# Sliding-window attention heads: one product per value tile for two query tiles

## The chip, the cores and the metric

One core of a Trainium2 chip runs the whole program in one launch. The metric is the device time in microseconds; of several runs the median is given. The five engines work from queues of their own and wait for each other through semaphores: the tensor engine (PE, with its weight loads PEld shown apart), the vector engine (DVE), the scalar engine (ACT), GpSimd (POOL) and the sync engine (SP), which issues the transfers.

## The reference

The reference is a model of four layers over 1024 tokens of 256 features; every layer normalises x and adds an attention-like branch and a feed-forward branch to it. The change lies in the attention of layer 1, which has 16 heads of 128 features, rotary positions and a window of 128 keys:

```python
valid = (k_pos > q_pos - WINDOW) & (k_pos <= q_pos)
attn = jnp.einsum('bhqd,bhkd->bhqk', q, k) * scale
attn = jax.nn.softmax(jnp.where(valid, attn, neg), axis=-1)
out = jnp.einsum('bhqk,bhkd->bhqd', attn, v)
return out.transpose(0, 2, 1, 3).reshape(Bsz, Ln, NUM_HEADS * HEAD_DIM) @ wo
```

A query sees itself and the 127 tokens before it. In tiles of 128 tokens, the queries of tile t need the keys and values of tile t and of tile t - 1, and no others; tile 0 needs only itself.

## The kernel before, in words

Everything stays on the chip between layers, with the 1024 tokens in NT = 8 tiles of 128. Layer 1 is a loop over heads, two heads an iteration (an even head, c = 0, and an odd one, c = 1), then some heads written out. Heads 0 to 13 all run the tensor engine's list `head` (L877). The last two have lists of their own, which are mixed with the mixture-of-experts branch and with the preparation of later layers (head 14 from L1013, head 15 from L1067).

A head works in four groups g of two tiles each:

- `scores` (L816) writes the scores of a group into bank 2 or 3; the vector engine finds the row maxima (`row_max`, L1875), and the scalar engine takes exponentials (`exponentials`, L1424, line L1428).
- `turn_probs` (L833, line L844) turns the probabilities of a group on the tensor engine into bank 4 or 5; the scalar engine copies them to the buffer pT1 (`keep_pT`, L1391, lines L1394, L1395, L1397) and counts `pT_ready`. In pT1 the blocks of 128 columns stand in the order tile 0 previous, tile 0 own, tile 1 previous, tile 1 own, and so on: block 2t holds the probabilities of the queries of tile t for the keys of tile t - 1, block 2t + 1 those for the keys of tile t.
- `weigh_values` (L847) forms the head's output, features by tokens, in banks 6 (groups 0 and 1) and 7 (groups 2 and 3). For each query tile it runs a product with the values of the tile before (L859) and one with its own values (L860), 128 columns each; tile 0 has only the second. That makes 15 products a head, 3 in group 0 and 4 in each other group. Each product is two matmul instructions in the trace, with two weight loads. It is called "values 0" to "values 3" below.
- When values 1 and values 3 are done, the scalar engine copies their bank (`keep_oT`, L1399, line L1401) and the vector engine forms the rounding rest (`rest_of_oT`, L1889); `project_out` (L864) multiplies with wo in three parts (`split_product`, L629, lines L633 to L635), and the vector engine adds the result to x (`add_head`, L1902).

All engines run in the order in which their lists were written. The tensor engine's list in a head is: the first two projections of the next head's keys and queries, scores of groups 2 and 3, turn 0, turn 1, projection 2, values 0, turn 2, projection 3, values 1, turn 3, values 2, values 3, then (odd heads) the first quarter of the next pair's value projection, scores of groups 0 and 1 of the next head, and `project_out` (in odd heads with the other three quarters of the value projection between its parts). The scalar engine's list (L1431) is: exponentials 0 and 1, copies of projections 0 and 1 (`keep_raw`, L1403, line L1408), exponentials 2, `keep_pT` 0 and 1, exponentials 3, rounding of wo (L1422) and, in even heads, of wv (L1383), copy of projection 2, `keep_pT` 2, copy of projection 3, `keep_oT` of bank 6, `keep_pT` 3, `keep_oT` of bank 7, rounding of the next wqk (L1414) and, in odd heads, three copies of value projections (L1388). `weigh_values` waits at its start for the `keep_pT` of its own group (L850).

Of the kernel before, what the change touches and what calls it, by code (L numbers as in the profile page):

```python
# [18 lines left out]
P = 128  # L19
T, D = 1024, 256  # L20
NT = T // P
# [3 lines left out]
TPB = BW // P  # L25
# [69 lines left out]
def build(nc, dram, out):  # L95

    ctx = ExitStack()
    with ctx:  # L98
# [33 lines left out]
        ps = [ctx.enter_context(nc.psum_tensor(f"bank{b}", [P, BW], F32))[:, :] for b in range(8)]  # L132
# [119 lines left out]
        m = Carve(early)  # L252
# [13 lines left out]
        m = Carve(arena0, m.at)  # L266
# [49 lines left out]
        m, z = Carve(arena1), Carve(zone, ARENA1 - ARENA)  # L316
# [8 lines left out]
        qT1, kT1, v1 = m.cols(T), m.cols(T), m.grid(NT, 2 * DH)  # L325
# [1 line left out]
        S1_at = m.at  # L327
        S1 = m.grid(NT, 2 * P)
        pT1_at = m.at
        pT1 = m.cols(NT * 2 * P).rearrange("p (t s q) -> p t s q", t=NT, s=2)  # L330
        bwt = Carve(arena1, pT1_at).grid(2, D)
        bw_alpha = Carve(arena1, pT1_at + 2 * D).cols(2)
        oT1 = [z.cols(T) for _ in range(2)]
# [36 lines left out]
        m = Carve(arena)  # L370
# [6 lines left out]
        m = Carve(arena)  # L377
# [209 lines left out]
        def _(pe):  # L587
# [38 lines left out]
            def tok(t):  # L626
                return slice(t * P, (t + 1) * P)
# [67 lines left out]
            for p in range(NT // 2):  # L695
                g = g_ktok[p]
                reuse(g)
                for tt in range(2):
                    for k in range(KD):
                        last = pe.transpose(g.ps[:, tt * D + k * P:tt * D + (k + 1) * P], k0[:, k, tok(2 * p + tt)], ident)  # L700
# [39 lines left out]
            for c in range(NT):  # L740
# [9 lines left out]
                if c < NT - 1:  # L750
                    g = g_kv0[c]
                    reuse(g)
                    for k in range(KD):
                        last = pe.matmul(g.ps[:, tok(k)], ktok[:, c, tok(k)], v0[:, c, tok(k)], start=True, stop=True)
                    last.then_inc(g.full_sem, 1)
                gate_up0(c, 1, 0)
                g = g_o0[c]
                reuse(g)
                if c > 0:
                    pe.wait_ge(kvbd_ready, c + 1)  # L760
                    for k in range(KD):
                        pe.matmul(g.ps[:, tok(k)], kvbd[:, c, tok(k)], q0[:, k, tok(c)], start=(k == 0), stop=False,
                                  skip_group_check=True)
# [16 lines left out]
            for b in range(NB):  # L780
                turn_xn(1, xn1, b)
                g = g_affT[b]
                stay_busy(g, D, 3)
                pe.wait_ge(xT1_kept, KD * (b + 1))
                for k in range(KD):
                    last = pe.matmul(g.ps[0:ER, :], lB[:, B_GATE + k * ER:B_GATE + (k + 1) * ER], xT[:, k, b * BW:(b + 1) * BW],
                                     start=(k == 0), stop=(k == KD - 1))
# [59 lines left out]
            def weigh_values(h, pair, c, g, base):  # L847

                mine = slice(c * DH, (c + 1) * DH)
                pe.wait_ge(pT_ready, h * 4 + (g + 1))  # L850
                if g % 2 == 0:
                    pe.wait_ge(*base["left"][6 + g // 2])
                    pe.wait_ge(x_added, h * 4 + (base["added"] - 3 + g // 2))
                if g == 0:
                    pe.wait_ge(v1_ready, pair * 4 + 4)
                for tt in range(2):
                    t = 2 * g + tt
                    if t:
                        pe.matmul(ps[6 + g // 2][:, tok(t % TPB)], v1[:, t - 1, mine], pT1[:, t, 0, :], start=True, stop=False)  # L859
                    last = pe.matmul(ps[6 + g // 2][:, tok(t % TPB)], v1[:, t, mine], pT1[:, t, 1, :], start=(t == 0), stop=True)  # L860
                if g % 2:
                    last.then_inc(bank_full[6 + g // 2], 1)

# [13 lines left out]
            def head(pair, c, all_scores=False):  # L877

                h, next_pair = pair * 2 + c, None if c else pair
                project_qk(h + 1, 0, next_pair)  # L880
                project_qk(h + 1, 1, next_pair)
                scores(h, [2, 3])
                turn_probs(h, 0, HEAD0)
                turn_probs(h, 1, HEAD0)
                project_qk(h + 1, 2)
                weigh_values(h, pair, c, 0, HEAD0)
                turn_probs(h, 2, HEAD0)
                project_qk(h + 1, 3)
                weigh_values(h, pair, c, 1, HEAD0)
                turn_probs(h, 3, HEAD0)  # L890
                weigh_values(h, pair, c, 2, HEAD0)
                weigh_values(h, pair, c, 3, HEAD0)
                if c:
                    project_v(pair + 1, 0)
                scores(h + 1, [0, 1])
                for p in range(NT // 2):
                    project_out(h, p)
                    if c and p < NT // 2 - 1:
                        project_v(pair + 1, p + 1)
                if all_scores:  # L900
                    scores(h + 1, [2, 3])
# [8 lines left out]
            for t in range(NT):  # L910
                last = pe.transpose(g_aff.ps[:, t * ER:(t + 1) * ER], affT[:, tok(t)], ident[0:ER, 0:ER])
# [9 lines left out]
            for b in range(NB):  # L921
                g = g_sT[b]
                reuse(g)
                for tt in range(TPB):
                    last = pe.transpose(g.ps[0:ER, tok(tt)], score[:, b * TPB + tt, :], ident)
# [58 lines left out]
            for b in range(NB):  # L984
                for k in range(KD):
                    g = g_tx[b][k]
                    reuse(g)
                    for tt in range(TPB):
                        last = pe.transpose(g.ps[:, tok(tt)], xg[:, b * TPB + tt, tok(k)], ident)
# [94 lines left out]
            g = g_bwT  # L1084
            reuse(g)
            for k in range(KD):
                for o in range(KD):
                    last = pe.transpose(g.ps[:, k * D + o * P:k * D + (o + 1) * P], bw[:, o, tok(k)], ident)
# [1534 lines left out]
```

## Time and profile before

| | us |
|---|---|
| three runs | 670.2, 670.71, 672.2 |
| median | 670.71 |
| the profiled execution | 673.55 |
| its span, first to last instruction | 671.8 |
| PE busy in the span | 641.9 |
| DVE, ACT, POOL busy | 531.8, 343.8, 336.8 |

The profile is of one execution. A row of the timeline gives the start and the length in microseconds, the engine, the line, the operation, the operands and, after x, how many like instructions were merged; a bracket at its end gives the engine's idle time before it and what ended it. A row of the view by windows gives the stretch, its length, the busy time of each engine that is asked for with the number of instructions (all five stand as PE, PEld, DVE, ACT, POOL), the granted tensor clock as a share of full speed, the busy share of the DMA engines and GB/s. A row of the view by lines gives busy time and the mean length of one in ns, then the idle time before. Lengths of matmuls are pipelined: the distance from one start to the next is what a matmul costs in a stream.

### The profile page before, as it was taken

Reading aid. Unit: us, or ns where it says so; the run is one execution under the profiler, and the core shown is the slowest. Engines: PE = TensorE matmul, PEld = TensorE weight load, DVE = VectorE, ACT = ScalarE, POOL = GpSimd, SP = SyncE. Lnnn points to the kernel's source line nnn. Section 1 sums busy time; section 2 is a strip of 40 time slices with the busy share of each in tenths; the row PEclk is TensorE's granted clock in tenths of the full one; section 3 lists DMA queues with packets and bytes.
Section 4 is the critical chain, followed back from the end, with each engine's and each line's share of the span. In section 5 each row is a group of like instructions: output and inputs, shape, how many; then the busy total and the mean of one; then the engine's idle time right before and its main releaser. Section 6 shows DMA issues by size and latency. Waiting matters only on the chain. (4 is left out here: it accounts for less than half of the span.)

```text
span 671.8 us, 13478 instructions
## 1 busy us (share of the span) xinstructions
PE 641.9 (96%) x4850; PEld 508.0 (76%) x4850; DVE 531.8 (79%) x1076; ACT 343.8 (51%) x754; POOL 336.8 (50%) x267
## 2 busy tenths in 40 slices
PE   8998999999799999999999999999998899999987
PEld 3445888788478988889898787987986765867766
DVE  4378777698599998998999987666762789979993
ACT  1596221400546576665657554575633565268841
POOL 1063555592267668484867746988456314320000
PEclk9999999999999999999999998999998899999989
DMA  8801000000601101010100101101414100100001
GB/s 259 350 0 65 1 2 1 2 0 0 243 17 31 35 8 39 16 39 23 39 23 8 39 16 46 48 30 32 149 48 102 38 11 1 40 0 1 1 0 64
DMA packets 14792, 31.38 MB, mean 47 GB/s; under 512 B 1853, under 2 KB 8603, under 8 KB 14173
## 3 DMA queue, kind: packets, MB, share of 16 engines
q1 hardware_dynamic: 13069, 27.25, 12.4%
q0 software_dynamic: 1536, 3.15, 1.8%
q8 instruction: 28, 0.46, 0.3%
q10 hardware_dynamic: 144, 0.40, 0.2%
q14 instruction: 15, 0.12, 0.1%
HBM read 26.59 MB, written 5.24 MB: 47 GB/s over the span
## 5 line engine op out<-in xcount | busy, mean ns | idle before, releaser
L633 PE MATMUL bank<-zone 128*128 128x256 f32 (+1 forms) x472 | 165.5, 351 | 5.3 <-DVE arena L1873 2.3
L635 PE MATMUL bank<-zone 128*128 128x256 f32 (+1 forms) x472 | 156.8, 332 | 0.7 <-issue 0.7
L634 PE MATMUL bank<-zone 128*128 128x256 f32 (+1 forms) x472 | 156.8, 332 | 0.0
L2397 POOL TENSOR_TENSOR arena<-arena 128x512 f32<-128x512 f32 x64 | 82.8, 1293 | 60.2 <-ACT arena L1408 60.2
L633 PEld LDWEIGHTS bank<-zone 128*128 128x128 f32 x472 | 89.3, 189 | 21.6 <-issue 8.9
L635 PEld LDWEIGHTS bank<-zone 128*128 128x128 f32 x472 | 89.2, 189 | 10.0 <-issue 0.9
L634 PEld LDWEIGHTS bank<-zone 128*128 128x128 f32 x472 | 89.6, 190 | 6.3 <-issue 0.3
L2402 POOL TENSOR_TENSOR arena<-arena 128x512 f32<-128x512 f32 x64 | 83.6, 1306 | 15.9 <-DVE arena L1873 7.9
L1428 ACT ACTIVATE arena<-arena 128x256 f32<-128x256 f32 (+1 forms) x128 | 62.1, 486 | 43.6 <-DVE arena L1882 39.9
L1872 DVE TENSOR_TENSOR arena<-bank,arena 64x512 f32<-64x512 f32 x64 | 44.4, 693 | 27.0 <-ACT arena L1408 25.5
L1882 DVE CUSTOM_DVE_ANT_0 arena<-bank,const 128x256 f32<-128x256 f32 (+1 forms) x128 | 45.7, 405 | 20.5 <-remote 11.8
L1902 DVE SCALAR_TENSOR_TENSOR x<-bank,arena,x 128x256 f32<-128x256 f32 x128 | 52.9, 473 | 6.3 <-PE bank L635 4.5
L860 PE MATMUL bank<-arena 128*128 128x128 f32 x256 | 51.7, 283 | 4.5 <-ACT arena L1395 3.8
L2359 POOL TENSOR_TENSOR zone<-arena,zone 128x512 fp32r<-128x512 f32 (+1 forms) x39 | 40.8, 1056 | 28.6 <-ACT zone L1422 14.5
L1408 ACT ACTIVATE arena<-bank 128x512 f32<-128x512 f32 x64 | 37.6, 590 | 32.5 <-PE bank L635 32.2
L859 PE MATMUL bank<-arena 128*128 128x128 f32 x224 | 46.2, 286 | 2.4 <-issue 1.9
L860 PEld LDWEIGHTS bank<-arena 128*128 128x128 f32 x256 | 39.5, 195 | 10.6 <-issue 6.4
L1873 DVE TENSOR_TENSOR arena<-bank,arena 64x512 f32<-64x512 f32 x64 | 43.8, 684 | 0.8
L829 PE MATMUL bank<-arena 128*32 128x160 f32 x896 | 38.9, 308 | 1.1 <-issue 1.0
L859 PEld LDWEIGHTS bank<-arena 128*128 128x128 f32 x224 | 35.7, 193 | 5.3 <-issue 2.8
L1388 ACT ACTIVATE arena<-bank 128x512 f32<-128x512 f32 x32 | 19.1, 598 | 36.4 <-PE bank L635 36.3
L2503 POOL TENSOR_TENSOR arena<-arena,minus_half 128x4 f32<-128x4 f32 x2 | 2.0, 1013 | 70.1 <-DVE arena L2211 70.1
(304 smaller groups left out, 1340.5 us busy)
## 6 DMA issues: line engine op xcount, KB each, us to landing
arena<-in_qk SPq DMA_DIRECT2D x16, 256.0 KB
arena<-in_tern SPq DMA_DIRECT2D x1, 3072.0 KB, 21.8
arena<-in_wv SPq DMA_DIRECT2D x8, 256.0 KB, 2.9
arena<-in_wo SPq DMA_DIRECT2D x16, 128.0 KB, 2.1
arena<-in_wr SPq DMA_DIRECT2D x1, 1792.0 KB, 10.7
lB<-in_lB SPq DMA_DIRECT2D x1, 1288.5 KB, 24.4
xg_rows<-arena SPq DMA_DIRECT2D x1, 1024.0 KB
arena<-in_cossin SPq DMA_DIRECT2D x2, 512.0 KB, 5.7
```

Of the source, the lines that this page charges most:

```text
L633: pe.matmul(dst, lhi, rhi, start=(n == 0), stop=False)
L634: pe.matmul(dst, lhi, rlo, start=False, stop=False)
L635: last = pe.matmul(dst, llo, rhi, start=False, stop=(n == len(terms) - 1 and not open_end))
L859: pe.matmul(ps[6 + g // 2][:, tok(t % TPB)], v1[:, t - 1, mine], pT1[:, t, 0, :], start=True, stop=False)
L860: last = pe.matmul(ps[6 + g // 2][:, tok(t % TPB)], v1[:, t, mine], pT1[:, t, 1, :], start=(t == 0), stop=True)
L1428: last = act.activation(S1[:, t, lo:], S1[:, t, lo:], ACT.Exp, scale=-1.0, bias=nmax[:, t:t + 1], accum_out=rsum[:, t:t + 1])
L1872: dve.tensor_tensor(qsin[0:64, j, :], ps[j % 2][64:128, :], sinT[64:128, at], ALU.mult)
L1873: dve.tensor_tensor(qsin[64:128, j, :], ps[j % 2][0:64, :], sinT[0:64, at], ALU.mult).then_inc(rope_half, 1)
L1882: last = dve.tensor_tensor_reduce(S1[:, t, lo:], ps[2 + g % 2][:, tt * 2 * P + lo:(tt + 1) * 2 * P], winmask[:, lo:], -SC1, 3.0e38, ALU.ad ...
L1902: last = dve.scalar_tensor_tensor(out=x[:, t, :], in0=ps[bank][:, tt * D:(tt + 1) * D], scalar=rinv[:, t:t + 1], in1=x[:, t, :], op0=ALU.m ...
L2397: pool.tensor_tensor(qraw[:, j, :], qraw[:, j, :], cosT[:, at], ALU.mult).then_inc(cos_done, 1)
L2402: pool.tensor_tensor((kT1, qT1)[j % 2][:, at], qraw[:, j, :], qsin[:, j, :], ALU.add).then_inc(qk_ready, 1)
```

## The change

The 15 products of a head become nine. The weights of a product are the values of tile t as before; the moving operand is now blocks 2t + 1 and 2t + 2 of pT1, which are neighbours: the probabilities of the tile's own queries and those of the next tile's queries. The output is 256 columns, added into two query tiles. At the edges of a bank (tile 3 for the queries of tile 3 and for those of tile 4, and tile 7) a product keeps 128 columns. Only the first product of a bank has `start`; the later ones add where a column was written and write where it was not.

By groups: values 0 has one product of 256 columns (tile 0); values 1 has tiles 1 and 2 with 256 and tile 3 with 128; values 2 has tile 3 with 128 (for the queries of tile 4) and tile 4 with 256; values 3 has tiles 5 and 6 with 256 and tile 7 with 128. The sum is 1920 columns, as with 15 times 128. The waits at the start of each group stay as they were, and so do all other engines' lists.

```diff
-        pT1 = m.cols(NT * 2 * P).rearrange("p (t s q) -> p t s q", t=NT, s=2)
+        turned_probs = m.cols(NT * 2 * P)
+        pT1 = turned_probs.rearrange("p (t s q) -> p t s q", t=NT, s=2)
...
-                for tt in range(2):
-                    t = 2 * g + tt
-                    if t:
-                        pe.matmul(ps[6 + g // 2][:, tok(t % TPB)], v1[:, t - 1, mine], pT1[:, t, 0, :], start=True, stop=False)
-                    last = pe.matmul(ps[6 + g // 2][:, tok(t % TPB)], v1[:, t, mine], pT1[:, t, 1, :], start=(t == 0), stop=True)
+
+                first_tile, past_tile = 2 * g - 1, 2 * g + (2 if g % 2 else 1)
+                for t in range(max(first_tile, 0), past_tile):
+                    lo, hi = max(2 * t + 1, TPB * (g // 2) * 2), min(2 * t + 3, TPB * (g // 2 + 1) * 2)
+                    to = ps[6 + g // 2][:, (lo // 2 % TPB) * P:(lo // 2 % TPB) * P + (hi - lo) * P]
+                    last = pe.matmul(to, v1[:, t, mine], turned_probs[:, lo * P:hi * P], start=(t == max(first_tile, 0) and g % 2 == 0),
+                                     stop=(t == past_tile - 1 and g % 2 == 1), skip_group_check=True)
```

## Rows read from the trace of the kernel before

**Rows 1.** The page, busy time of each engine.
```profile
PE 641.9 (96%) x4850; PEld 508.0 (76%) x4850; DVE 531.8 (79%) x1076; ACT 343.8 (51%) x754; POOL 336.8 (50%) x267
```
**Rows 2.** View by windows, all engines, two stretches of four heads each.
```profile
220.30:297.00 76.70, 76.52 (x697) 67.08 (x694) 70.44 (x161) 48.96 (x130) 50.56 (x43) 1.00 0.10 28
297.00:374.00 77.00, 76.91 (x700) 67.72 (x700) 71.42 (x164) 49.17 (x130) 51.12 (x42) 1.00 0.10 27
```
**Rows 3.** Timeline, PE, first and last product of values 2 in an odd head.
```profile
303.19 0.39 PE L859 MATMUL bank<-arena 128*128 128x128 f32 x2
...
303.86 0.39 PE L860 MATMUL bank<-arena 128*128 128x128 f32 x2
```
**Rows 4.** Timeline, PE, 59 matmuls of 256 columns of the same type in a stream.
```profile
147.79 12.90 PE L623 MATMUL bank<-early,arena 128*128 128x256 f32 x59
```
**Rows 5.** Timeline, PE, PEld and ACT, around values 3 of the odd head.
```profile
302.75 0.60 PE L844 MATMUL bank<-const,arena 128*128 128x128 f32 x4
302.95 0.60 ACT L1401 ACTIVATE zone<-bank 128x512 fp32r<-128x512 f32 x1 [0.29 <-PE bank L860]
303.45 0.59 ACT L1397 ACTIVATE arena<-bank 128x512 f32<-128x512 f32 x1
303.75 0.30 PEld L860 LDWEIGHTS bank<-arena 128*128 128x128 f32 x2
304.09 0.30 PEld L859 LDWEIGHTS bank<-arena 128*128 128x128 f32 x2
```
**Rows 6.** Timeline, ACT, PEld and PE, around values 3 of an even head.
```profile
287.02 0.61 ACT L1397 ACTIVATE arena<-bank 128x512 f32<-128x512 f32 x1
287.28 0.30 PEld L860 LDWEIGHTS bank<-arena 128*128 128x128 f32 x2
287.68 0.30 PEld L859 LDWEIGHTS bank<-arena 128*128 128x128 f32 x2
288.68 0.39 PE L825 MATMUL bank<-arena 128*128 128x128 f32 x2
```
**Rows 7.** View by windows, ACT alone, exponentials 3 to keep_pT 3 of that even head.
```profile
283.28:287.63 4.35, 4.35 (x11) 1.00 0.09 30
```
**Rows 8.** Timeline, ACT, DVE and PEld, into an even head (274) and an odd (295).
```profile
273.63 0.60 ACT L1388 ACTIVATE arena<-bank 128x512 f32<-128x512 f32 x1 [1.53 <-PE bank L635]
274.25 1.28 ACT L1465 ACT_TABLE_LOAD   x1
...
278.11 0.58 ACT L1408 ACTIVATE arena<-bank 128x512 f32<-128x512 f32 x1
278.81 0.69 DVE L1872 TENSOR_TENSOR arena<-bank,arena 64x512 f32<-64x512 f32 x1 [0.20 <-ACT arena L1408]
...
294.55 0.60 ACT L1408 ACTIVATE arena<-bank 128x512 f32<-128x512 f32 x1 [1.79 <-PE bank L635]
295.27 0.69 DVE L1872 TENSOR_TENSOR arena<-bank,arena 64x512 f32<-64x512 f32 x1 [0.69 <-ACT arena L1408]
...
298.69 0.37 ACT L1395 ACTIVATE arena<-bank 128x256 f32<-128x256 f32 x1
299.27 0.30 PEld L860 LDWEIGHTS bank<-arena 128*128 128x128 f32 x2 [0.36 <-issue]
```
**Rows 9.** Timeline, PE and DVE, heads 14 and 15.
```profile
515.08 0.40 PE L859 MATMUL bank<-arena 128*128 128x128 f32 x2 [0.70 <-issue]
522.92 3.12 PE L829 MATMUL bank<-arena 128*32 128x160 f32 x32 [1.03 <-issue]
523.81 0.42 DVE L1882 CUSTOM_DVE_ANT_0 arena<-bank,const 128x256 f32<-128x256 f32 x1 [7.88 <-remote]
527.49 0.39 PE L633 MATMUL bank<-zone 128*128 128x256 f32 x1 [0.36 <-DVE zone L1889]
535.04 0.36 PE L633 MATMUL bank<-zone 128*128 128x256 f32 x1 [0.19 <-DVE zone L1889]
```
**Rows 10.** View by lines, weight loads of the own-tile products, heads 0 to 13.
```profile
L860 PEld LDWEIGHTS bank<-arena 128*128 128x128 f32 x224 | 33.9, 191 | 9.6 <-issue 5.5 <-ACT arena L1395 4.1
```

## The prediction

> **What bounds the kernel now.** I read the page first: PE is busy for 96% of the span, and no other engine comes near it [rows 1]. That says nothing yet of the heads, so the view by windows comes next, over two stretches of four heads each, 220 to 374 us: PE is busy for 153.4 of 153.7 us, at full granted clock, DVE for 141.9 [rows 2]. A head takes about 19 us, and in it PE is the engine that everything queues behind. But a busy PE in these rows is not a PE that never waits, since the length of a matmul runs past the start of the next. What it waits for is seen in the starts, so the third view is the timeline of one odd head and one even head, PE, its weight loads and ACT side by side.
>
> What the reader is to see there is the place where the probabilities of group 3 arrive. In the odd head ACT ends its copy of them (L1397) at 303.45 + 0.59 = 304.04, and the first weight load of values 3 starts at 304.09 [rows 5]. The two loads before it start at 303.75 and 0.11 later, so it could have started at 303.97: it waited 0.12 us, and it started 0.05 us after ACT was done. In the even head the copy ends at 287.02 + 0.61 = 287.63, the load starts at 287.68, again 0.05 us behind, and 0.18 us after its turn at 287.50 [rows 6]. The same step is late in all 14 heads of the common list: 0.12 us in the seven odd ones, 0.18 us or more in the seven even ones. So values 3 starts when ACT says so, in every head, and not when values 2 is over.
>
> **The change part by part.** A stream of products of 128 columns has one start every (303.86 - 303.19) / 3 = 0.223 us, two matmuls of 0.1115 each [rows 3]. Products of 256 columns of this type are in the trace too: 59 matmuls of L623 take 12.90 us to the end of the last; less its own length of 0.38, that is 12.52 / 58 = 0.216 a matmul and 0.432 a product [rows 4]. So two small products cost 0.446 and a wide one 0.432; the columns stay, and almost all of the cost is columns. By groups:
>
> Values 0: 3 x 0.223 = 0.669 becomes 0.432, or -0.237. Values 1: 0.892 becomes 2 x 0.432 + 0.223 = 1.087, or +0.195. Values 2: 0.892 becomes 0.655, or -0.237. Values 3: 0.892 becomes 1.087, or +0.195. In a stream without waits that is -0.084 us a head and -1.34 us over 16 heads, 0.2%.
>
> The waits decide what is left of it. Values 0 starts behind ACT's copy that begins at 298.69 (end 299.06, load 299.27), which no part of the change moves [rows 8]; values 1 follows it without a wait, so its end comes 0.042 us sooner. Behind it stand turn 3 and values 2 on PE, and on ACT the copy of bank 6 and the copy of the turned group 3. In the odd head ACT sits idle for 0.29 us until values 1 is done and then needs 1.09 us for both copies [rows 5]; its end moves with values 1, by -0.042. Values 2 now ends 0.237 + 0.042 us sooner, and PE waits that much longer: the wait goes from 0.12 to 0.35. Values 3 starts 0.042 sooner and takes 0.195 more: **+0.153 us** in an odd head. In the even head ACT has no idle time at all from exponentials 3 to the end of that copy, 4.35 of 4.35 us [rows 7], so the copy ends when it did, values 3 starts when it did, and the head is longer by **+0.195 us**. What the change saves lies ahead of the wait, and what it adds lies behind it.
>
> Does the delay reach the end? After values 3 PE goes on without another engine ahead of it. Into an even head, ACT waits 1.53 us for PE's third value projection, and from there its table load, exponentials and first copy run as one chain, on whose end DVE waits 0.20 us; into an odd head ACT waits 1.79 us for PE's projection and DVE then 0.69 us for ACT [rows 8]. The next values 0 waits on the end of exactly these chains (load at 299.27, after 0.36 us of idle weight path). They start from PE, so they shift with it, and nothing takes the delay up. I count it in full.
>
> Sum over heads 0 to 13: 7 x 0.195 + 7 x 0.153 = +2.44 us. Head 14: values 2 and 3 run from 515.08 to 522.92, 16 matmuls in 7.84 us, because PE gets its instructions late there, while DVE stands for 7.88 us until 523.81; PE's later products wait for DVE (L633 at 527.49) [rows 9]. DVE's time is the cover, so I cost both the ten matmuls in place of 16 and the shifts at nothing; without the cover it is the second rival. Head 15: values run without such a wait, -0.08 us, but PE then waits 0.19 us for DVE at 535.04 [rows 9]; nothing again.
>
> Two costs are not in the trace. A wide product adds into 128 columns that the product just before wrote. Today's pairs (L859, then L860) do that in all 128 columns and keep the step of 0.223 [rows 3]; the bound below is nothing, the bound above one matmul's length less its step, 0.28 - 0.11 = 0.17 (the two of a product share 0.39 us), twice in values 3, or 0.33 us a head and 4.7 us in all. I take nothing, for the row shows that very case. The other is `start` on the first product of a bank alone: the same instruction with a flag, between nothing and nothing.
>
> The sum stands against the profiled execution: 673.55 + 2.44 = 675.99, a factor of 1.0036. That execution is 0.4% above the median of the runs, 670.71; by the same factor the median becomes **673.1**.
>
> **The rivals.** *The next wait takes it up (not slower).* PE waits before values 0 in every head, 0.36 us of idle weight path at 299.27 [rows 8]. If the chain that ends this wait were paced by something other than PE, the longer values 3 would vanish there and only the stream's gain would show. It decides from the point where DVE's or ACT's idle time at the head's start is nothing. Against it stand the 0.20 and 0.69 us of DVE and the 1.53 and 1.79 us of ACT [rows 8]; for it that DVE's 0.20 us is hardly more than the delay itself. It gives between 670.7 and 670.71 - 1.34 = 669.4.
>
> *Head 14 pays for instructions.* If the stretch of 7.84 us is on the path and shrinks with its matmuls, 6 / 16 of it goes, 2.94 us, and with the 2.44 the time is 670.2. Against it: DVE comes back at 523.81 whatever PE did.
>
> *Weight loads set the pace (faster).* A load lasts 191 ns, more than a step of 111.5 [rows 10]. If each of the 192 removed matmuls had paid the 0.08 us between them, up to 15.3 us would go, and the time with the late values 3 would be 657.9. The starts exclude this: 128 columns cost 0.1115 and 256 cost 0.216, so a matmul pays 0.007 us besides its columns, 1.34 us over 192, which is the sum above. The Trainium skill (TensorE: Matmul & The Clock Gate, Back-to-back issue gap) says that weight loads and matmuls together set the spacing in a real kernel, 81 ns at 128 columns against 56 for a matmul alone. By that, an estimate from its figures, 25 ns for each of 192 would give 4.8 us back and turn the forecast into a gain; the trace, with 0.007 us, disagrees.
>
> **How the numbers follow.** The forecast has 0.70, the wait that takes it up 0.18, head 14 0.08, weight loads 0.02, and 0.02 is left for what I don't see. About 0.3%, 2.0 us, is what a measurement of this kernel can tell from no change. The forecast's 2.44 us is just over it, so of its 0.70 some 0.52 is slower and 0.18 the same. Same: 0.18 + 0.16 + 0.06 = 0.40, with 0.16 from the first rival and 0.06 from the second. Faster: the rest of these two and the weight loads, 0.06. Slower: 0.54. The forecast's own range is 672.1 (part of the delay lost in some heads) to 674.3 (some cost of the shared columns). The whole range goes from the first rival's 669.4 to 674.6; the 4.7 us of shared columns are left out above, since the row of the very case excludes them, and so are the weight loads below.
>
> **What would show it.** Values 0 to 3 with 2, 6, 4 and 6 matmuls a head, at steps of 0.216 and 0.1115. The first load of values 3 still 0.05 us after the end of L1397, now 0.35 to 0.4 us after its turn, in all 14 heads. Values 3 longer by 0.195. ACT's idle time before L1401 of the second bank longer, the distance from one head to the next 0.15 to 0.2 us more. I am wrong if values 3 no longer waits for L1397, if the wait before values 0 shrinks by as much, or if the granted clock falls in other places than before.

## The result and the profile after

The changed kernel takes 673.61 us, the median of 36 runs (671.59 to 676.7), against 670.87 us for the kernel before, measured beside it (36 runs, 668.1 to 673.12). The ratio is 1.0041 with a 95% interval of 1.0031 to 1.005: 2.7 us slower, where 2.4 us were forecast. The profiled execution took 673.32 us, its span is 671.5; it says little of the difference by itself, since the one of before [rows 1 to 10] took 673.55. The lines of the changed kernel have other numbers: its one product line is L862, the turn is L845, the copies are L1400 (group 3) and L1404 (a bank).

The page, busy time by engine. PE has 192 matmuls fewer and is 1.8 us less busy than in [rows 1], and the time rose all the same.

```profile
PE 640.1 (95%) x4658; PEld 497.1 (74%) x4658; DVE 532.4 (79%) x1076; ACT 343.3 (51%) x754; POOL 336.5 (50%) x267
```

The timeline of the changed kernel, PE, PEld and ACT, around values 3: first the odd head that answers to [rows 5], then the even head that answers to [rows 6].

```profile
302.24 0.60 PE L845 MATMUL bank<-const,arena 128*128 128x128 f32 x4
302.44 0.60 ACT L1404 ACTIVATE zone<-bank 128x512 fp32r<-128x512 f32 x1 [0.35 <-PE bank L862]
302.57 0.53 PEld L862 LDWEIGHTS bank<-arena 128*128 128x128 f32 x4
302.67 2.25 PE L862 MATMUL bank<-arena 128*128 128x128 f32 x10
302.93 0.59 ACT L1400 ACTIVATE arena<-bank 128x512 f32<-128x512 f32 x1
303.57 1.16 PEld L862 LDWEIGHTS bank<-arena 128*128 128x128 f32 x6 [0.48 <-ACT arena L1400]
304.68 0.37 PE L634 MATMUL bank<-zone 128*128 128x256 f32 x1
...
285.82 0.60 ACT L1404 ACTIVATE zone<-bank 128x512 fp32r<-128x512 f32 x1
285.94 0.82 PE L862 MATMUL bank<-arena 128*128 128x128 f32 x4
286.30 0.61 ACT L1400 ACTIVATE arena<-bank 128x512 f32<-128x512 f32 x1
286.96 1.16 PEld L862 LDWEIGHTS bank<-arena 128*128 128x128 f32 x6 [0.60 <-ACT arena L1400]
288.15 0.28 PE L826 MATMUL bank<-arena 128*128 128x128 f32 x1
```

In the odd head ACT ends the copy of group 3 at 302.93 + 0.59 = 303.52 and the first load of values 3 starts at 303.57; in the even head it is 286.91 and 286.96. Both are 0.05 us behind ACT, as before, but the weight path now idles 0.48 and 0.60 us ahead of them. Values 2 got shorter, and PE stands longer for the same copy. On ACT the idle time before the copy of the second bank grew with it, from 1.25 to 1.44 us in every one of the 14 heads. ACT in the even head still has no break; its window alone, the answer to [rows 7], has the columns of the view by windows:

```profile
282.56:286.91 4.35, 4.34 (x11) 1.00 0.10 30
```

**The distance from one head to the next** is the cleanest measure. The timeline of PE gives the first matmul of values 0 in each head; the start of a head less that of the one before is a head's price, free of everything ahead of it and behind it. Before, three of these starts (heads 4, 5, 6):

```profile
282.82 0.46 PE L860 MATMUL bank<-arena 128*128 128x128 f32 x2
...
299.30 0.46 PE L860 MATMUL bank<-arena 128*128 128x128 f32 x2
...
321.52 0.46 PE L860 MATMUL bank<-arena 128*128 128x128 f32 x2
```

and after:

```profile
282.09 0.67 PE L862 MATMUL bank<-arena 128*128 128x256 f32 x2
...
298.82 0.67 PE L862 MATMUL bank<-arena 128*128 128x256 f32 x2
...
321.19 0.67 PE L862 MATMUL bank<-arena 128*128 128x256 f32 x2
```

From head 4 to head 5 it is 16.48 before and 16.73 after, from 5 to 6 it is 22.22 and 22.37. The means of four such distances each (from heads 0, 2, 4, 6 and from heads 1, 3, 5, 7), for every kernel that was run, with the difference to before (the starts are read to 0.01 us, so differences below some 0.01 say nothing):

| kernel | from an even head, us | from an odd head, us |
|---|---|---|
| before | 16.495 | 22.200 |
| after | 16.695 (+0.200) | 22.350 (+0.150) |
| wide in bank 6 only | 16.497 (+0.002) | 22.163 (-0.037) |
| wide in bank 7 only | 16.688 (+0.193) | 22.390 (+0.190) |
| ten products | 16.465 (-0.030) | 22.155 (-0.045) |
| 15 products, turn 3 early | 16.348 (-0.147) | 22.092 (-0.108) |
| nine products, turn 3 early | 16.358 (-0.137) | 22.005 (-0.195) |
| the same again | 16.350 (-0.145) | 22.007 (-0.193) |
| and wv's split later on ACT | 16.358 (-0.137) | 22.007 (-0.193) |
| and wqk's split earlier on POOL | 16.225 (-0.270) | 22.000 (-0.200) |

The forecast was +0.195 and +0.153; the trace has +0.200 and +0.150. "Turn 3 early" and the edits of the last two rows are explained with the experiments.

### The profile page after: what moved, and what is told of

Read it like the earlier page. It is cut to its first block and busy times, and to the rows that moved or that the text cites. A ratio compares the mean times of both kernels' runs of the same rounds, so it can differ in the third digit from the quotient of the medians.

```text
span 671.5 us, 13094 instructions
## 1 busy us (share of the span) xinstructions
PE 640.1 (95%) x4658; PEld 497.1 (74%) x4658; DVE 532.4 (79%) x1076; ACT 343.3 (51%) x754; POOL 336.5 (50%) x267
## 5 line engine op out<-in xcount | busy, mean ns | idle before, releaser
L862 PE MATMUL bank<-arena 128*128 128x256 f32 (+1 forms) x288 | 64.8, 353 | 5.8 <-ACT arena L1398 3.3
L862 PEld LDWEIGHTS bank<-arena 128*128 128x128 f32 x288 | 48.3, 190 | 21.7 <-ACT arena L1400 8.0
L2362 POOL TENSOR_TENSOR zone<-arena,zone 128x512 fp32r<-128x512 f32 (+1 forms) x39 | 41.2, 1064 | 27.7 <-ACT zone L1425 13.8
L830 PE MATMUL bank<-arena 128*32 128x160 f32 x896 | 41.3, 304 | 5.6 <-issue 5.6
L830 PEld LDWEIGHTS bank<-arena 128*32 128x32 f32 x896 | 26.7, 110 | 16.7 <-issue 13.6
L1404 ACT ACTIVATE zone<-bank 128x512 fp32r<-128x512 f32 x32 | 19.1, 597 | 33.5 <-PE bank L862 24.8
```

Of the source, the lines that this page charges most:

```text
L830: last = pe.matmul(ps[2 + g % 2][rows_out, at:at + P + 32], qT1[:, t * P + 32 * i:t * P + 32 * i + 32], kT1[:, t * P - P + 32 * i:t * P + ...
L862: last = pe.matmul(to, v1[:, t, mine], turned_probs[:, lo * P:hi * P], start=(t == max(first_tile, 0) and g % 2 == 0), stop=(t == past_til ...
```

## The experiments

**Which bank costs.** The theory was that a wide product saves nothing ahead of the wait, in values 2, and costs its length behind it, in values 3. So the change was made in one bank alone. First in values 0 and 1 only, where the time behind a wide product is used up by the wait at values 3:

```diff
+                if g < 2:
+                    first_tile, past_tile = 2 * g - 1, 2 * g + (2 if g % 2 else 1)
+                    for t in range(max(first_tile, 0), past_tile):
...
+                else:
+                    for tt in range(2):
+                        t = 2 * g + tt
+                        if t:
+                            pe.matmul(ps[6 + g // 2][:, tok(t % TPB)], v1[:, t - 1, mine], pT1[:, t, 0, :], start=True, stop=False)
...
```

> Wide products only in values 0 and 1 (bank 6), values 2 and 3 with seven and eight products' worth of 128 columns as before. Theory (the late copy of the turned group 3 gates values 3, and only what lies behind it counts): values 1 ends 0.042 us sooner, which moves the copy in the 7 odd heads and not in the 7 even ones; 7 x -0.042 = -0.3 us, ratio to the kernel before 0.9996, inside 0.999 to 1.001. In its profile the first load of values 3 stays 0.05 us behind the end of L1397's copy and its lateness against its turn stays near 0.12 (odd) and 0.18 us (even). Rival (a wide product costs more by itself, since it adds into columns that are still being written): half of the loss stands here, three of six shared column blocks, +1.4 us, ratio 1.002.

670.51 us against 670.47, ratio 1.0002 (0.999 to 1.0015). The even heads keep their length to 0.002 us and the odd ones lose 0.037, where the theory had 0 and 0.042. The same edit the other way round, `if g >= 2`:

> Wide products only in values 2 and 3 (bank 7), values 0 and 1 as before. Theory: the copy of the turned group 3 stays where it was, values 3 starts as before and takes 1.087 in place of 0.892 us: 14 x 0.195 = +2.7 us, ratio 1.0041, the whole loss of the change and no less. Values 3 late against its turn by 0.12 + 0.237 = 0.36 us in odd heads and 0.42 in even ones. Rival (wide products cost more by themselves): half of the loss, +1.4 us, ratio 1.002.

672.73 against 670.47, ratio 1.0039 (1.0023 to 1.0054): 2.3 us, and within the interval the whole loss of the change, from bank 7. The timeline of this kernel, PEld and ACT, odd head:

```profile
303.82 0.53 PEld L862 LDWEIGHTS bank<-arena 128*128 128x128 f32 x4
304.19 0.59 ACT L1406 ACTIVATE arena<-bank 128x512 f32<-128x512 f32 x1
304.83 0.30 PEld L862 LDWEIGHTS bank<-arena 128*128 128x128 f32 x2 [0.48 <-ACT arena L1406]
```

The copy ends at 304.78 and the load follows 0.05 later, 0.48 us of idle weight path ahead of it, as in the changed kernel. With bank 6 as before, an odd head pays +0.190 and no longer +0.150: the 0.04 is what values 1 gained in the changed kernel, and it counts only in the heads in which ACT waits for values 1.

**Does the place of the columns decide, or their number?** Tile 5's product of 256 columns was cut in two, and its first half, the own queries of tile 5, was done in values 2. Values 3 then has the 512 columns that it had before the change.

```diff
+            NINE_AND_ONE = [[(0, 1, 3)], [(1, 3, 5), (2, 5, 7), (3, 7, 8)],
+                            [(3, 8, 9), (4, 9, 11), (5, 11, 12)], [(5, 12, 13), (6, 13, 15), (7, 15, 16)]]
...
-                for t in range(max(first_tile, 0), past_tile):
-                    lo, hi = max(2 * t + 1, TPB * (g // 2) * 2), min(2 * t + 3, TPB * (g // 2 + 1) * 2)
...
+                for t, lo, hi in NINE_AND_ONE[g]:
```

An entry names the tile of values and the blocks of probabilities from the second number up to the third; without the cut the last two lists would be 3 with 8 to 9 and 4 with 9 to 11, then 5 with 11 to 13 and the rest as here.

> Ten products a head: the wide product of tile 5 is split, its own queries' 128 columns go back into values 2, the next tile's stay in values 3. Values 2 and 3 then take 0.223 + 0.432 + 0.223 = 0.878 us each (before 0.892 each). Theory: nothing is moved behind the wait any more; odd heads -0.042 - 0.014, even heads -0.014: 7 x -0.056 + 7 x -0.014 = -0.5 us, ratio 0.9993, the loss gone though nine of ten products are those of the change. Rival (wide products cost more by themselves): five of ten products are still wide and as many column blocks are shared, so most of the loss stays, +2 us, ratio 1.003.

669.96 against 670.47, ratio 0.9994 (0.9979 to 1.0008), and the distances fell by 0.030 and 0.045. Ten products are no slower than 15, nine are. So the loss is not in the wide form; it is in the 128 columns that it moved from ahead of the wait to behind it.

**Is it the wait?** In the kernel before, turn 3 was put ahead of values 1 on PE, and on ACT the copy of turn 3 ahead of the copy of bank 6. ACT then has the probabilities of group 3 before PE needs them.

```diff
                 project_qk(h + 1, 3)
-                weigh_values(h, pair, c, 1, HEAD0)
                 turn_probs(h, 3, HEAD0)
+                weigh_values(h, pair, c, 1, HEAD0)
...
-                keep_oT(h, 0, base)
                 keep_pT(h, 3, base)
+                keep_oT(h, 0, base)
```

> The kernel before (15 products), with two steps moved in heads 0 to 13: the tensor engine turns group 3 ahead of values 1, and the scalar engine copies the turned group 3 ahead of bank 6. The copy is then done before values 3 has its turn. Theory: the lateness of values 3 goes, 7 x 0.12 in odd heads and 0.18, or 0.34 in heads 10 and 12, in even ones: 0.82 + 1.60 = 2.4 us less, ratio 0.9964, and its first load no longer follows the copy by 0.05 us. Rival (the wait is taken up by the next head's waits, so it never counted): no change, ratio 1.000.

669.11 against 670.53, ratio 0.998 (0.9964 to 0.9996). The timeline of this kernel, PEld, last product of values 2 and first of values 3 in an odd head:

```profile
301.12 0.30 PEld L860 LDWEIGHTS bank<-arena 128*128 128x128 f32 x2
301.34 0.30 PEld L859 LDWEIGHTS bank<-arena 128*128 128x128 f32 x2
```

The step from product to product is 0.22 and the wait is gone, in all 14 heads. The odd heads gained 0.108 of the 0.12 that the wait had cost them; the even ones 0.147, of 0.18. From head 12 to 13 only 0.19 of the expected 0.34 came back, and from head 9 to 10 nothing. Sign and place are right, and the size is too large in the expectation (0.9964). The same edit on the nine products:

> The same two steps moved, with the nine products of the change. Theory: with the copy early, the 128 columns moved from values 2 to values 3 lie beside nothing, and only the stream's price is left: the 2.4 us of the run with 15 products and 14 x 0.084 = 1.2 us on top, 3.6 us less than the kernel before, ratio 0.9946, and about 0.9982 of the run with 15 products; faster than both kernels. Rival (wide products cost more by themselves): it stays above the run with 15 products by the change's 2.7 us, ratio near 1.0005.

668.25 against 670.53, ratio 0.9968 (0.9951 to 0.9985), and in a second round of runs 668.27 against 671.20, 0.9956 (0.9938 to 0.9975). Both ratios are above the expected 0.9946. The kernel is faster than the one before, but the early turn alone does part of that. Against the 15 products with the same early turn, the nine take 0.087 us less in an odd head (22.005 and 22.092; the stream's sum has 0.084) and no less in an even one (16.358 and 16.348). The medians, 668.25 and 669.11, have overlapping intervals, so that nine are better than 15 here rests on the odd heads.

Against the kernel before, the odd heads gave all that the sum has (0.12 of wait and 0.084 of stream: 0.204; measured 0.195). The even heads gave 0.137 of 0.18 + 0.084 = 0.264. Where did the other 0.13 go?

**First answer, and it fell.** In the even heads the first load of values 3 still came late, and ACT had no break there. The timeline of this kernel, PEld, in the even head (the load at 285.25 is the first of values 3, the last of values 2 started at 284.94):

```profile
284.72 0.41 PEld L862 LDWEIGHTS bank<-arena 128*128 128x128 f32 x3
...
285.25 0.19 PEld L862 LDWEIGHTS bank<-arena 128*128 128x128 f32 x1
```

So 0.52 us of other work was taken out of ACT's chain:

```diff
                 round_wo(h)
-                if not c:
-                    round_wv(pair + 1)
                 keep_raw(h + 1, 2)
...
                 keep_oT(h, 1, base)
+                if not c:
+                    round_wv(pair + 1)
```

> The nine products with turn 3 ahead of values 1, and in the even heads ACT's first half of the value weights' split (L1386, a step of 0.52 us) moved from the middle of its chain to behind its copy of bank 7, where it was idle for about a microsecond. Theory: what was left of the waits at values 3 in the even heads (0.09 to 0.23 us each, about 0.8 us in all) is there because ACT works without a break in those heads; with 0.52 us taken out of that chain the loads of values 3 follow at their own step of 0.216 in all 14 heads, and the time goes from 0.9968 of the kernel before to 0.9956. Rival: the split is needed, or the exponentials behind it are held up, so that the wait before the next values 0 takes it up: 0.9968 or more.

> The nine products with turn 3 ahead of values 1 once more, beside the kernel with the split moved: 0.9968 of the kernel before, and 0.001 above the kernel with the split moved by the theory, level with it by the rival.

669.52 against 671.20, ratio 0.9977 (0.996 to 0.9995). The loads did come to follow each other at 0.216 in all 14 heads, but the distances in the table did not move (16.358 and 22.007, as without the edit). The timeline shows why, PE, values 1 to 3 of the even head without the edit:

```profile
283.63 2.99 PE L862 MATMUL bank<-arena 128*128 128x256 f32 x16
286.46 0.39 PE L826 MATMUL bank<-arena 128*128 128x128 f32 x2
```

and with it:

```profile
284.20 2.99 PE L862 MATMUL bank<-arena 128*128 128x256 f32 x16
287.03 0.39 PE L826 MATMUL bank<-arena 128*128 128x128 f32 x2
```

Both take 2.83 us, which is what ten matmuls of 0.216 and six of 0.1115 take without any wait. A load runs ahead of its matmul, and one that is 0.09 us late there delays nothing. What remained in even heads 0 to 8 was no wait at values 3 at all. In heads 10 and 12 the load was 0.23 and 0.22 us late and values 1 to 3 took 2.95 and 2.94 us: some 0.11 of wait was left there. With the edit it is gone, and the distance from head 10 fell from 18.77 to 18.63, but that from head 12 did not fall (18.13 and 18.17). The medians differ by 1.2 us and the distances of heads 0 to 7 by nothing; the mean granted clock of the repetition's runs is 0.991 and that of the runs with the edit 0.988, and the difference goes with it. So the expected 0.9956 was not reached by the edit and was measured for the kernel without it.

**Second answer.** The loss had to lie behind values 3. In [rows 8] the way from there into the odd head goes through PE's first projections of queries and keys. The timeline of the kernel with nine products and turn 3 early, POOL and PEld, at the first of these projections:

```profile
288.01 1.30 POOL L2405 TENSOR_TENSOR arena<-arena 128x512 f32<-128x512 f32 x1
289.27 1.30 POOL L2362 TENSOR_TENSOR zone<-arena,zone 128x512 fp32r<-128x512 f32 x1
290.43 0.19 PEld L636 LDWEIGHTS bank<-zone 128*128 128x128 f32 x1
290.69 0.19 PEld L634 LDWEIGHTS bank<-zone 128*128 128x128 f32 x1
290.80 0.19 PEld L635 LDWEIGHTS bank<-zone 128*128 128x128 f32 x1
```

The load at 290.69 stands 0.26 us behind the one ahead of it, where the step is 0.12. It is the first that needs POOL's split of the next query and key weights (L2362), which ends at 289.27 + 1.30 = 290.57; the load follows 0.12 us behind that end. The timeline of the kernel before, same place:

```profile
291.19 1.31 POOL L2359 TENSOR_TENSOR zone<-arena,zone 128x512 fp32r<-128x512 f32 x1
292.65 0.19 PEld L635 LDWEIGHTS bank<-zone 128*128 128x128 f32 x1
292.77 0.19 PEld L633 LDWEIGHTS bank<-zone 128*128 128x128 f32 x1
```

The split ends at 292.50 and the load comes at 292.77, at its own step of 0.12 and 0.27 us behind the split. With the 0.12 that the load needs behind the split, 0.15 us were to spare; an even head that gets 0.264 shorter ahead of this place uses them up and waits for the rest. So POOL's split was put ahead of its last rotation, in the even heads of the loop:

```diff
                     pool.tensor_tensor(qraw[:, j, :], qraw[:, j, :], cosT[:, at], ALU.mult).then_inc(cos_done, 1)
                     pool.wait_ge(cos_done, h * 4 + (j + 1))
+                    if j == 3:
+                        ahead()
...
-                for c in range(2):
-                    beside_head(i * 2 + c)
-                    rest_of_wqk(i * 2 + (c + 2))
-                    if c == 0:
-                        rest_of_wv(i + 1)
+                beside_head(i * 2, ahead=lambda: rest_of_wqk(i * 2 + 2))
+                rest_of_wv(i + 1)
+                beside_head(i * 2 + 1)
+                rest_of_wqk(i * 2 + 3)
```

> The nine products with turn 3 ahead of values 1, and on POOL, in the even heads of its loop, the second half of the split of the next query and key weights (L2362, 1.27 us) ahead of the last rotation (L2405) and no longer behind it. Theory: what the even heads gave back with turn 3 early is a new wait of PE's, 0.13 us at the first load of the next query projection, which comes behind POOL's split; with the split 1.3 us earlier that load follows at its own step of 0.12, the distance from an even head's values 0 to the next head's goes from 16.36 to 16.24 us in heads 0 to 8, the other distances stay, and six even heads give 0.7 us, 0.001 of the time: 0.996 of the kernel before less 0.001, or 0.995. Rival: PE waits there for DVE, whose chain has no idle time in the even heads, and the distance stays 16.36; the time stays 0.996.

667.95 against 670.29, ratio 0.9971 (0.9957 to 0.9985). The expected 0.995 lies below the interval; the mean granted clock is 0.992 for the runs of before here and 0.990 for these. The median cannot tell 0.001, the trace can. The timeline, POOL and PEld, same place:

```profile
288.49 1.30 POOL L2362 TENSOR_TENSOR zone<-arena,zone 128x512 fp32r<-128x512 f32 x1 [0.16 <-POOL arena L2400]
289.74 1.32 POOL L2407 TENSOR_TENSOR arena<-arena 128x512 f32<-128x512 f32 x1
290.88 0.19 PEld L636 LDWEIGHTS bank<-zone 128*128 128x128 f32 x1
291.00 0.19 PEld L634 LDWEIGHTS bank<-zone 128*128 128x128 f32 x1
291.12 0.19 PEld L635 LDWEIGHTS bank<-zone 128*128 128x128 f32 x1
```

The load is at its step of 0.12, and an even head is shorter by 0.270 than before, the whole 0.264 of the sum. The rival, DVE's chain without idle time, falls: up to 292.86 DVE has none here either, and the distance fell all the same. Heads 0, 2, 4 and 6 gained by the edit; from head 8 it is 18.13 without and 18.15 with it, so four heads give 0.5 us, where six and 0.7 were expected. The edit was not tried with 15 products. By the distances this is the shortest of all; by the medians the three kernels of nine products and turn 3 early, without ACT's edit, cannot be told apart (667.95, 668.25, 668.27), and each beats both the kernel before and the changed one.

## Why the prediction was right

**The place of the wait** held: values 3 starts 0.05 us behind ACT in every head, before and after. **Its growth** held too. The ten matmuls of values 2 and 3 take 2.01 us in the odd head and 2.21 in the even one (302.67 to 304.68, 285.94 to 288.15). Without a wait they take 10 steps, six of 0.216 and four of 0.1115, or 1.742; in the odd heads the next instruction follows 0.08 sooner (2.75 against 2.83 us for values 1 to 3, where nothing waits), so 1.66. PE therefore waits 0.35 and 0.47 us. The text had 0.12 + 0.23 = 0.35 for the odd head; for the even head it said no more than "0.35 to 0.4", though by its own terms it is 0.18 + 0.237 + 0.042 = 0.46. The sign as the prediction worded it, the first load 0.35 to 0.4 us after its turn, reads 0.46 in the odd heads and 0.56 or more in the even ones; the last section has the reason for the difference to PE's 0.35 and 0.47. The sum did not hang on that, since it went by the end of ACT's copy.

**The price of a head** is +0.200 and +0.150 against +0.195 and +0.153. That values 0 and 1 give nothing in the even heads and 0.04 in the odd ones is shown by the kernel with bank 6 alone; that the whole loss is in bank 7, by the other one. **The shared columns** cost nothing: wide products that add into the columns of the product before keep 0.216 a matmul. **Weight loads** set no pace. The kernel with bank 6 alone drops six weight loads and six matmuls a head, ahead of the wait, so that only an odd head can show it: 0.037 us, or 0.006 a matmul, where the prediction had 0.007. By the estimate of 25 ns a matmul that the prediction worked out from the Trainium skill (TensorE: Matmul & The Clock Gate, Back-to-back issue gap) it would have been 0.15; the trace does not bear the estimate out.

**The next wait takes it up** was given 0.18 as a rival for the whole, and it does hold in a few heads. The distance from head 9 to 10 grew by 0.06 only (22.82 to 22.88), that from 12 to 13 not at all (18.39 to 18.36): ahead of values 0 of heads 10 and 13 the weight path idles for 1.12 and 2.10 us, waiting for ACT's copy, in the kernel before, and 1.01 and 1.55 after. From head 11 to 12 the profiles of the changed kernel, of bank 6 alone and of nine products with turn 3 early agree at 22.40 to 22.42. So three of the 14 delays (of heads 9, 11 and 12) are lost wholly or for the most part, and the sentence "nothing takes the delay up" was wrong for these heads: the term "7 x 0.195 + 7 x 0.153 = 2.44" is some 0.4 too large, at about 2.0.

The medians show 2.7 nevertheless, and the rest goes with the clock. Among runs with the same mean granted clock (92 of before from the experiments, 38 of after) the difference is 2.3 us at 0.986 (7 and 9 runs), 2.2 at 0.989 (means of 671.03 and 673.25, 20 and 11 runs), 2.0 at 0.990 (19 and 8) and 2.0 at 0.992 (20 and 2). But 24 of the 92 have 0.995, and one of the 38. Two small misses cancelled, and that 673.1 came so close to 673.61 is in part luck. Whether the changed kernel brings on the lower clock, or the chips and the hour did, was not tried; the kernels with wide products in one bank have none of 12 runs each at 0.995, that with ten products two, and the kernels with early turn 3 have one, four, none, four and one of 12 runs at 0.995, with no pattern by their waits.

One of the prediction's own signs of being wrong did appear: the granted clock falls in other places than before (a fall at 413.7 us in the profile before, none there after). It could not decide anything, since two profiles of one and the same kernel, the nine products with turn 3 early, differ in the same way: over 411 to 417 us the granted clock is 1.00 in the first and 0.72 in the second. Of the other two signs, the first stayed away: values 3 waits for the copy in all 14 heads. The second showed clearly in the two places named above only, ahead of heads 10 and 13. The upper bounds of the ranges, 674.3 and 674.6, were set without a sum.

**Head 14** was costed at nothing. The time bears that out as far as it can be read, but not the argument. The timeline of the changed kernel, PE and DVE, against [rows 9]:

```profile
512.31 1.90 PE L862 MATMUL bank<-arena 128*128 128x128 f32 x10
514.14 0.59 PE L830 MATMUL bank<-arena 128*32 128x160 f32 x9
515.10 0.42 DVE L1885 CUSTOM_DVE_ANT_0 arena<-bank,const 128x256 f32<-128x256 f32 x1 [3.75 <-remote]
...
522.11 1.15 PE L830 MATMUL bank<-arena 128*32 128x160 f32 x4 [0.69 <-issue]
524.24 1.12 PE L830 MATMUL bank<-arena 128*32 128x160 f32 x4 [0.98 <-issue]
525.29 0.58 PE L634 MATMUL bank<-zone 128*128 128x256 f32 x1
```

The ten matmuls took 1.83 us and not 7.84, and PE's instructions came late all the same: they are late at the scores behind them, until 525. Of the 7.84 us a part was at the lower clock, too: from 516 to 526.5 us the granted clock was 0.51 in the profile before. The difference is not made by the six matmuls that are gone. With 16 matmuls there, values 2 and 3 took 1.88 us in the kernel with bank 6 alone and 1.88 in that with 15 products and turn 3 early. So the place of the lateness is not a matter of the change, and the second rival had no ground. From values 0 of head 14 to those of head 15 it is 23.99 us before and 24.38 after; in the kernels with turn 3 early it is between 21.3 and 25.0. The two ends of that range differ in the granted clock of the stretch, 0.84 and 0.73; so nothing below a microsecond can be read there.

Nor was DVE's time the cover. The instruction of DVE that started at 523.81 before takes the row maxima of the scores behind values 3. It follows PE's scores by 0.89 us before (522.92 to 523.81) and by 0.96 after (514.14 to 515.10): it waited for PE, and "DVE comes back at 523.81 whatever PE did" is wrong. That the term is nothing all the same is luck. Why PE's instructions come late there stays open.

**The expectations** of the turn 3 kernels were too large by one step: they took the whole stream gain and the whole wait, and named no next wait for an even head. It was 0.15 us behind, on POOL, and took about half of an even head's gain with nine products.

## What to carry to other kernels

Ahead of a wait that another engine ends, saved time buys nothing, and work moved behind it costs its full length: cut a group of products so that the columns stay on the side of the wait on which the engine is idle, or move the wait's source first. The order of the two edits decides their sign here: nine products cost 0.4% behind a late copy, and once the copy was early they took 0.087 us less in an odd head than 15. When a wait is removed, look up the next wait on the same path and how far it stands behind, before summing.

## What was not expected of the hardware

The granted clock falls to half for stretches that differ between executions of the same kernel, as told above, and of like kernels. The view by windows, PE, before:

```profile
413.00:417.50 4.50, 3.88 (x10) 0.62 0.30 91
515.00:531.00 16.00, 12.29 (x79) 0.68 0.24 55
```

and after:

```profile
413.00:417.50 4.50, 3.69 (x32) 1.00 0.35 102
515.00:531.00 16.00, 10.58 (x54) 0.68 0.27 65
```

Before has a fall of 3.4 us at 413.7 (a clock of 1.2 GHz and not 2.4), the changed kernel's profile has none there. That one stretch spoils heads 10 to 12 of this pair of profiles for a comparison. Over a whole run it is as large as the effect: in the second round of the nine products with turn 3 early, one run at a mean clock of 0.984 took 671.5 us and four at 0.995 took 666.7 on average. With an effect of 2 us, the distances between heads within one profile tell more than the medians of a dozen runs.

A weight load may be late by some 0.10 us behind a matmul of 256 columns, and nothing is lost: in the changed kernel the first load of values 3 starts 0.675 us behind the load ahead of it in an odd head and 0.79 in an even one, so 0.46 and 0.57 past its step of 0.216, and PE waits 0.35 and 0.47. Behind a matmul of 128 columns, in the odd heads of the kernel before, the load is 0.12 late and costs 0.11: values 2 and 3 take 1.82 us there and 1.71 with turn 3 early.
